# An audio tower on one NeuronCore: a new order of all five engines, with an opening and a closing of their own

## The chip, the cores and the metric

The kernel runs on one core of a Trainium2 chip, as one program with five engine streams: TensorE (PE in the profile), VectorE (DVE), ScalarE (ACT), GpSimd (POOL) and SyncE (SP), which issues all DMAs. The metric is the device time of one execution in microseconds (us), the median over runs.

## What is computed

```python
# tokens: x (32, 1, 10240), C = 128 channels, DMLP = 512
h = relu(cnorm(conv(x, w0, 10 taps, stride 5)))      # 2048 positions
h = relu(cnorm(conv(h, w1, 8 taps, stride 4)))       # 512
h = relu(cnorm(conv(h, w2, 4 taps, stride 2)))       # 256
h = relu(cnorm(conv(h, w3, 4 taps, stride 2)))       # 128
f = transpose(h)                                     # (32, 128 positions, 128 channels)
imp = sigmoid(mlp3(gelu(mlp2(gelu(mlp1(f)))))) + 1e-5
imp = imp / sum(imp) * 64;  cs = cumsum(imp)
d = shares of each position in 64 pools, from cs     # maximum(cs - n, 0), differences
h = relu(cnorm(transpose(einsum(d, f))))             # (32, 128, 64)
# attention over 128 rows of 64, only the upper half of each row's scores kept
h = h + softmax(s * (s >= 64th largest of s)) @ v @ W_out      # on layernorm(h)
# expert layers
h = h + ffn(layernorm(h))    # in -> 2 x (shared + routed expert + residual, relu) -> out
```

`cnorm` normalises over the channels and scales by channel. Each convolution and each MLP product is done as three matmuls (high x high, low x high and high x low parts of the operands) to keep float32 accuracy.

## The kernel before

**Tiling.** The 32 examples are worked on in eight groups g of four (GB = 4). The first stages of a group are done in two halves k of two examples. Matmuls take 128 x 128 weights and 512 columns wherever the shapes allow.

**Stages of a group.** SyncE loads x (`load_x`). TensorE's `quad_form`, VectorE's `quad_x`, TensorE's `var0`, VectorE's `root0` (an inverse square root in ten Newton steps, one waiting for the other) with `spread_0`, and TensorE's `spread0` give the scale for conv0's output norm ahead of conv0; `scale_x` applies it. `x_high` (ScalarE) and `x_low` (GpSimd) split the result, and `stack_x` (SyncE, nine DMAs for a half) stacks the parts for `conv0`. conv0 has eight phases t per half; for each, ScalarE takes the high part (`relu0`) and VectorE the low part (`low0`), out of PSUM banks pZ0 and pZ1 in turn. pZ1 is also the bank of quad_form, var0 and spread0. Then come conv1 (two outputs r of eight taps, in halves of four taps, so twelve matmuls for a half output), conv2 (one for each k), conv3 (one), and for each the norm: `squares` (ScalarE), `var` (TensorE, 128x1 matmuls), `eps` (VectorE), `rootn` (GpSimd), `spread` (TensorE, 128x128), `norm` (VectorE), `relu` (ScalarE), `high` and `low` and `pads` (GpSimd). After conv3 (norm 3): `mlp1`, `gelu1`, `mlp2`, `gelu2`, `sum_g2`, `mlp3`, `exp3`, `sigmoid`, `total`, `normalise`, `cumsum`, `overs`, `shares`, `copy_shares`, `f_transposes`, `centre_f`, `pool`, norm 4. Then attention: `ln1_stats`, `ln_root`, `ln1_apply`, `x_transposes`, `x_rows`, `queries`, `q_rows`, `scores`, `copy_scores`, eight rounds of `topk` and `mask` (VectorE), `exps`, `values`, `v_rows`, `e_transposes`, `e_rows`, `attend`, `add_attn`. Last the experts: `ln2_stats`, `ln2_apply`, `x2_transposes`, `ffn_in`, two times `ffn_layer` (one 512-column matmul and 16 of 64 columns), `ffn_out`, `result`, `store`. pT is the one PSUM bank for all of attention, the experts and f_transposes, so these take turns.

**What sets the order.** Nothing is scheduled by a tool when it runs: each engine executes its own list, written by hand as a function `body(i)` that is called for i from -1 to 11. `stage` gives each body the groups that are in flight: gb = i, gc = i - 1, gd = i - 2, ge = i - 3, gf = i - 4. conv0 and conv1 are of gc, conv2 and conv3 of gd, mlp1 (2, 3), mlp2 and the pooling of ge, the rest of attention and the experts of gf. Whatever group does not exist is skipped. Engines meet by semaphores alone. `after` in TensorE's list (L349) puts the waits for a buffer's readers.

```python
            def after(*readers):

                for semaphore, per, count, g in readers:
                    if g is not None:
                        pe.wait_ge(semaphore, g * per + count)
                        return
```

**Before the first body** the conv0 weights are made from vectors; the conv1 to conv3 weights are centred by `conv_means` and `conv_centre` (VectorE), rounded by `conv_high` (ScalarE) and their low parts taken by `conv_low` (GpSimd), in two halves n. `later_small` and `later_mlp` prepare attention, routing and MLP weights. `move_first`, `move_second` and `move_last` sum the shared expert into the routed ones through memory (`add_shared`).

## Time and profile before

| what | us |
|---|---|
| median of three runs | 862.43 |
| lowest and highest | 862.25, 864.88 |
| the profiled execution's own time | 859.45 |
| its span, first to last instruction | 857.6 |
| TensorE busy in it | 759.4 |
| VectorE, ScalarE, GpSimd busy | 480.8, 337.3, 276.0 |
| mean granted clock of TensorE | 0.887 of full speed |

The profiled execution is one of its own, and all rows below are of it. Times in it count from its first instruction. A line "idle before <- releaser" says how long the engine had been idle and which instruction's semaphore ended that. L348 is the helper `mm`, so nearly all matmuls have that line, and one goes by the names: `out<-in` are the tensors. A granted clock of 1.00 is 2.4 GHz, 0.50 is 1.2 GHz, and a mean between them is a mix in time of the two.

### The profile page before, as it was taken

How to read it: one execution, taken by the hardware profiler on the slowest of the kernel's cores; microseconds unless marked ns; L12 is line 12 of the kernel's file. 1: busy time of each engine (PE TensorE's matmuls, PEld its weight loads, DVE VectorE, ACT ScalarE, POOL GpSimd, SP SyncE). 2: the span in 40 equal slices, each digit the busy share in tenths (PEclk: the TensorE clock that was granted, in tenths of full speed). 3: DMA queues.
4: the chain of work that ended last, by engine and by line, in shares of the span. 5: the costliest groups of instructions: out<-in, count | busy, mean ns of one | idle time of the engine just before them, and what ended most of it. 6: DMA issues, size and time to landing. Idle time of an engine off the chain costs nothing. (4 is left out here: it accounts for less than half of the span.)

```text
span 857.6 us, 11579 instructions
## 1 busy us (share of the span) xinstructions
PE 759.4 (89%) x3785; PEld 614.1 (72%) x3785; DVE 480.8 (56%) x1709; ACT 337.3 (39%) x577; POOL 276.0 (32%) x393
## 2 busy tenths in 40 slices
PE   4389898999899999999999999999989998887826
PEld 2267677887787788787878788778877887765614
DVE  5245435354496535955594348764775376275270
ACT  1122324543355415444544425633563346233211
POOL 2213334441543224332533143424342344220100
PEclk9996899998999869999999679999999999677555
DMA  5010240210011002010201002000200010010100
GB/s 174 25 35 17 67 133 4 87 31 4 28 57 34 0 1 78 14 34 1 71 20 34 0 21 71 22 14 7 75 15 12 19 39 1 7 50 1 50 6 7
DMA packets 26860, 29.25 MB, mean 34 GB/s; under 512 B 7936, under 2 KB 20656, under 8 KB 26544
## 3 DMA queue, kind: packets, MB, share of 16 engines
q1 hardware_dynamic: 26800, 28.51, 11.1%
q8 instruction: 30, 0.49, 0.2%
q14 instruction: 30, 0.25, 0.1%
HBM read 16.57 MB, written 3.28 MB: 23 GB/s over the span
## 5 line engine op out<-in xcount | busy, mean ns | idle before, releaser
L348 PE MATMUL pA<-h,wch 128*128 128x512 f32 x640 | 217.7, 422 | 4.4 <-POOL h L1394 4.4
L348 PEld LDWEIGHTS pA<-h,wch 128*128 128x128 f32 x640 | 122.5, 197 | 38.1 <-issue 8.5
L348 PE MATMUL pA<-h,wcl 128*128 128x512 f32 x320 | 130.5, 408 | 0.0
L742 ACT ACTIVATE h<-pZ 128x512 fp32r<-128x512 f32 x128 | 74.8, 597 | 135.6 <-PE pZ L348 135.2
L1078 DVE SCALAR_TENSOR_TENSOR h<-pZ,h 128x512 fp32r<-128x512 f32 x128 | 86.0, 686 | 70.1 <-ACT h L742 68.9
L1390 POOL TENSOR_TENSOR rstd<-vare,cst 128x4 f32<-128x4 f32 (+1 forms) x64 | 62.4, 976 | 170.1 <-DVE vare L1085 170.1
L348 PE MATMUL pZ<-xst,w0s 101*128 101x512 f32 x128 | 66.2, 543 | 24.9 <-DVE h L1078 12.7
L348 PEld LDWEIGHTS pA<-h,wcl 128*128 128x128 f32 x320 | 62.7, 196 | 15.7
L742 ACT ACTIVATE y<-y,vec 128x512 f32<-128x512 f32 (+1 forms) x64 | 50.1, 785 | 58.7 <-DVE y L1090 58.7
L1394 POOL TENSOR_SCALAR h<-y 128x512 fp32r<-128x512 f32 x48 | 32.1, 669 | 114.5 <-ACT y L742 98.5
L1418 POOL TENSOR_TENSOR h<-y,h 128x512 fp32r<-128x512 f32 x48 | 60.3, 1263 | 1.5
L348 PEld LDWEIGHTS pZ<-xst,w0s 101*128 101x128 f32 x128 | 26.4, 216 | 42.7 <-DVE h L1078 21.1
L348 PE MATMUL pV<-cst,rstd 128*128 128x128 f32 x384 | 55.4, 291 | 0.6 <-DVE vare L1085 0.3
L348 PEld LDWEIGHTS pV<-cst,rstd 128*128 128x128 f32 x384 | 52.6, 205 | 4.0 <-POOL rstd L1390 0.9
L348 PEld LDWEIGHTS pV<-cst,sq 128*128 128x128 f32 x384 | 50.6, 197 | 4.9 <-ACT sq L742 2.2
L348 PE MATMUL pM<-g1h,m2h 128*128 128x512 f32 x128 | 52.8, 412 | 0.5 <-DVE g1l L1106 0.5
L742 ACT ACTIVATE g<-pM,vec 128x512 f32<-128x512 f32 x64 | 43.1, 685 | 25.6 <-PE pM L348 17.9
L348 PE MATMUL pM<-g1l,m2h 128*128 128x512 f32 x128 | 51.6, 403 | 0.0
L348 PE MATMUL pM<-g1h,m2l 128*128 128x512 f32 x128 | 51.5, 402 | 0.0
L1210 DVE MATCH_REPLACE8 swork<-top,swork 128x128 f32<-128x128 f32 x192 | 50.8, 275 | 0.0
L348 PE MATMUL pV<-cst,sq 128*128 128x1 f32 x384 | 47.9, 246 | 1.2 <-ACT sq L742 1.2
L1206 DVE MAX8 top<-swork 128x8 f32<-128x128 f32 x224 | 48.4, 277 | 0.0
(176 smaller groups left out, 1326.9 us busy)
## 6 DMA issues: line engine op xcount, KB each, us to landing
wr<-sums SPq DMA_DIRECT2D x64, 128.0 KB, 2.0
xst<-xh SPq DMA_DIRECT2D x64, 66.0 KB
xt<-in_x SPq DMA_DIRECT2D x16, 176.0 KB
xst<-xl SPq DMA_DIRECT2D x32, 66.0 KB
wr<-in_wr SPq DMA_DIRECT2D x2, 1024.0 KB, 5.6
sums<-wr SPq DMA_DIRECT2D x2, 1024.0 KB, 4.9
xst<-xh SPq DMA_DIRECT2D x32, 44.0 KB
g<-in_wconv SPq DMA_DIRECT2D x1, 1024.0 KB, 8.7
```

Of the source, the lines that this page charges most:

```text
L348: return nc.tensor.matmul(out, lhs, rhs, start=start, stop=stop)
L742: return nc.scalar.activation(out, in_, func, **k)
L1078: V.scalar_tensor_tensor(out=h0[:, 1, j, :, 1:1 + NW], in0=pZ[t % 2][:, :].rearrange("p (b w) -> p b w", b=2), scalar=0.0, in1=h0[:, 0, j, ...
L1206: V.max(top[:, b, :], src[:, b, :]).then_inc(s_top, 1)
L1210: V.match_replace(swork[:, b, :], top[:, b, :], src[:, b, :], NEG).then_inc(s_top, 1)
L1390: return G.tensor_tensor(out, in_, cst[:, HALF:HALF + in_.shape[1]], ALU.pow)
L1394: return G.tensor_scalar(out, in_, 1.0, 0.0, ALU.mult, ALU.add)
L1418: G.tensor_tensor(out, src, hi.bitcast(F32), ALU.subtract).then_inc(ns[n]["lo"], 1)
```

## The change

Each engine gets three functions: `opening()`, `body(i)` for i from 2 to 5 only, and `closing()`, which lists one by one what is left, from conv0(5, 0, 1) on TensorE. `stage` and `after` are gone; their waits are written out. All helpers that issue instructions stay as they are, line for line, and so do all buffers. What moves within a body:

- TensorE's body begins with conv0(gc, 0, 1); conv0(gb, 0, 0), var(1, 4 gc + 3) (the third norm-1 variance), mlp1(gd, 2) and x_transposes(ge) now close the body before. `queries`, `scores` and `values` are of gf instead of ge (queries, scores), so an attention group begins with the next body. `x_transposes` waits for the `result` of the group before. `ffn_out` stands before it.
- `cumsum` and `shares` stand further apart, conv3 stands before `pool`, and the short steps behind conv3 come in one run.
- VectorE runs all top-k rounds of gf in one body, between its other steps; `sigmoid`, `normalise` and `overs` follow the mask.
- ScalarE has all four `gelu2` ahead of `exp3` and `exps`. The list that results holds 17 loads of function tables, where the old one holds 31.
- SyncE issues `load_experts(gf)` behind stack_x(gc, 1), in the body in which they are used.
- The opening gives x_high(0, 0) the place ahead of the first `conv_high`, and the second `conv_high` and `conv_low` stand ahead of x_high(0, 1) and x_low(0, 1). `root0` stands ahead of `conv_means`.

The core of the diff, for SyncE, TensorE (body and the end of the closing part), ScalarE, VectorE and GpSimd:

```diff
             def body(i):
-                ga, gb, gc, gd, ge, gf, gg = (stage(i, s) for s in range(-1, 6))
-                if gc is not None:
-                    stack_x(gc, 1)
-                    if gc == 1:
-                        move_second()
-                if gb is not None:
-                    load_x(gb, 1)
-                if ga is not None:
-                    load_x(ga, 0)
-                if gb is not None:
-                    stack_x(gb, 0)
-                    if gb == 1:
-                        move_first()
-                    if gb == 2:
-                        move_last()
-                if ge is not None:
-                    load_experts(ge)
-                if gf is not None:
+                ga, gb, gc, gd, ge, gf, gg = (i - s for s in range(-1, 6))
+                stack_x(gc, 1)
+                if gc == 1:
+                    move_second()
+                if 0 <= gf < NG:
+                    load_experts(gf)
+                load_x(gb, 1)
+                load_x(ga, 0)
+                stack_x(gb, 0)
+                if gb == 2:
+                    move_last()
+                if 0 <= gf < NG:
                     store(gf)
 
-            for i in range(-1, 12):
...
@@ -555,185 +574,600 @@
...
             def body(i):
-                ga, gb, gc, gd, ge, gf, gg = (stage(i, s) for s in range(-1, 6))
-                if gc is not None:
-                    conv0(gc, 0, 0)
-                if ge is not None:
-                    after((s_g1, 4, 1, ge))
-                    mlp1(ge, 2)
-                if gd is not None:
-                    after((ns[1]["eps"], 4, 3, gd))
-                    var(1, 4 * gd + 4, 1)
-                if gc is not None:
-                    after((s_quadx, 2, 2, gc))
-                    conv0(gc, 0, 1)
...
                     f_transposes(ge)
-                if gc is not None:
-                    conv1(gc, 0, 1, range(0, 4))
-                if gd is not None:
-                    spread(2, 2 * gd + 2)
-                if ge is not None:
-                    total(ge)
-                if gc is not None:
-                    conv0(gc, 1, 0)
-                    after((s_quadx, 2, 1, gb))
-                    conv0(gc, 1, 1)
-                if ge is not None:
-                    cumsum(ge)
-                if gc is not None:
-                    conv1(gc, 0, 1, range(4, 8))
-                    after((s_h0l, 16, 9, gc))
-                    conv0(gc, 1, 2)
-                if ge is not None:
-                    shares(ge)
-                if gc is not None:
-                    var(1, 4 * gc + 1)
-                    after((s_h0l, 16, 10, gc))
-                    conv0(gc, 1, 3)
-                if gf is not None:
+                var(1, 4 * gc + 1)
+                if i >= 3:
+                    pe.wait_ge(s_wmat, ge + 1)
+                conv3(gd)
+                pe.wait_ge(ns[1]["eps"], 4 * gc + 1)
+                var(1, 4 * gc + 2, 1)
+                pe.wait_ge(s_h0l, 16 * gc + 11)
+                conv0(gc, 1, 4)
+                if 0 <= ge < NG:
+                    pool(ge)
+                if 0 <= gf < NG:
                     x2_transposes(gf)
-                if gc is not None:
-                    after((s_h0l, 16, 11, gc))
-                    conv0(gc, 1, 4)
-                if ge is not None:
-                    pool(ge)
-                if gf is not None:
+                pe.wait_ge(s_h0l, 16 * gc + 12)
+                conv0(gc, 1, 5)
+                pe.wait_ge(ns[1]["eps"], 4 * gc + 2)
+                spread(1, 4 * gc + 1)
+                var(3, gd + 1)
+                pe.wait_ge(s_h0l, 16 * gc + 13)
+                conv0(gc, 1, 6)
+                if 0 <= gf < NG:
                     ffn_in(gf)
-                if gc is not None:
-                    after((s_h0l, 16, 12, gc))
-                    conv0(gc, 1, 5)
-                    after((s_h0l, 16, 13, gc))
-                    conv0(gc, 1, 6)
-                if gd is not None:
-                    conv3(gd)
-                if ge is not None:
+                pe.wait_ge(s_h0l, 16 * gc + 14)
+                conv0(gc, 1, 7)
+                if 0 <= ge < NG:
                     var(4, ge + 1, blocks=2)
-                if gc is not None:
-                    var(1, 4 * gc + 2, 1)
-                if gf is not None:
+                pe.wait_ge(ns[1]["z"], 4 * gc + 1)
+                spread(1, 4 * gc + 2, 1)
+                spread(3, gd + 1)
+                pe.wait_ge(s_h0l, 16 * gc + 16)
+                var0(gb, 0)
+                if 0 <= gf < NG:
                     ffn_layer(gf, 0)
-                if gc is not None:
-                    after((s_h0l, 16, 14, gc))
-                    conv0(gc, 1, 7)
-                if ge is not None:
+                conv1(gc, 1, 0, range(0, 4))
+                if 0 <= ge < NG:
                     spread(4, ge + 1, blocks=2)
-                if gc is not None:
-                    after((ns[1]["eps"], 4, 2, gc))
-                    spread(1, 4 * gc + 1)
-                if gd is not None:
-                    var(3, gd + 1)
-                if gb is not None:
-                    after((s_h0l, 16, 16, gc))
-                    var0(gb, 0)
-                if gc is not None:
-                    conv1(gc, 1, 0, range(0, 4))
-                if gf is not None:
+                spread0(gb, 0)
+                conv1(gc, 1, 0, range(4, 8))
+                conv1(gc, 1, 1, range(0, 4))
+                pe.wait_ge(s_xs, 2 * gb + 1)
+                quad_form(gb, 1)
+                if 0 <= gf < NG:
                     ffn_layer(gf, 1)
-                if gb is not None:
-                    spread0(gb, 0)
-                if gc is not None:
-                    spread(1, 4 * gc + 2, 1)
-                if ge is not None:
-                    after((s_u, 3, 3, gf))
+                mlp1(gd, 0)
+                mlp1(gd, 1)
+                if 0 <= gf < NG:
+                    ffn_out(gf)
+                conv1(gc, 1, 1, range(4, 8))
+                var(1, 4 * gc + 3)
+                conv0(gb, 0, 0)
+                pe.wait_ge(s_g1, 4 * gd + 1)
+                mlp1(gd, 2)
+                if 0 <= ge < NG:
+                    if i >= 4:
+                        pe.wait_ge(s_res, gf + 1)
                     x_transposes(ge)
...
+                pool(7)
+                x2_transposes(6)
+                ffn_in(6)
+                var(4, 8, blocks=2)
+                ffn_layer(6, 0)
+                spread(4, 8, blocks=2)
+                ffn_layer(6, 1)
+                ffn_out(6)
+                pe.wait_ge(s_res, 7)
+                x_transposes(7)
+                queries(7)
+                scores(7)
+                pe.wait_ge(s_s, 8)
+                values(7)
+                e_transposes(7)
+                attend(7)
+                x2_transposes(7)
...
@@ -841,114 +1275,337 @@
...
+
+            def opening():
+                x_high(0, 0)
+                conv_high(0)
+                relu0(0, 0, 0)
+                relu0(0, 0, 1)
+                relu0(0, 0, 2)
+                relu0(0, 0, 3)
+                relu0(0, 0, 4)
+                relu0(0, 0, 5)
+                relu0(0, 0, 6)
+                relu0(0, 0, 7)
+                conv_high(1)
+                x_high(0, 1)
+                squares(1, 1, pA[0][:, :])
...
@@ -1238,147 +1895,436 @@
...
+                if 0 <= ge < NG:
+                    low1(ge, 3)
+                norm(1, 4 * gd + 3)
+                root0(gc, 1)
+                norm(1, 4 * gd + 4, 1)
+                spread_0(gc, 1)
+                if 0 <= gf < NG:
+                    topk(gf, 0)
+                low0(gc, 0, 4)
+                if 0 <= gf < NG:
+                    topk(gf, 1)
+                eps(2, 2 * gd + 1)
+                low0(gc, 0, 5)
+                if 0 <= gf < NG:
+                    topk(gf, 2)
+                if 0 <= ge < NG:
...
@@ -1491,73 +2437,226 @@
...
+            def opening():
+                x_low(0, 0)
+                conv_low(0)
+                pads0(0, 0)
+                conv_low(1)
+                x_low(0, 1)
+                rootn(1, 1)
...
```

Where the rows stand in the new order, at three places. First TensorE between conv3 and the next conv1, in a full iteration. Before, behind the last matmul of conv3 (`pM<-h`, of gd; `cst,sq` is var, `cst,rstd` is spread, `onehot,brs` and `ub,wr` are a layer, `cst,quad` is var0):

```order
L348 MATMUL pM<-cst,sq_0 128x1 x2
L348 MATMUL pV<-cst,sq_1 128x1 x4
L348 MATMUL pT<-onehot,brs 128x512
L348 MATMUL pT<-ub,wr 128x64 x8
L348 MATMUL pZ<-xst,w0s 128x512
L348 MATMUL pM<-cst,rstd_0 128x128 x2
L348 MATMUL pV<-cst,rstd_0 128x128 x4
L348 MATMUL pM<-cst,sq_0 128x1 x4
L348 MATMUL pZ<-cst,quad 128x8 x4
```

Now, from pool on (`wmat,ftc`; conv3 and one var and conv0 stand just ahead, and the first layer and then conv1 just behind):

```order
L374 MATMUL pM<-wmat,ftc 128x64 x4
L550 MATMUL pT<-cst,l2x 64x128 x4
L374 MATMUL pZ<-xst,w0s 128x512
L374 MATMUL pV<-cst,rstd_0 128x128 x4
L374 MATMUL pM<-cst,sq_0 128x1 x4
L374 MATMUL pZ<-xst,w0s 128x512
L374 MATMUL pT<-l2t,wi 128x512
L374 MATMUL pZ<-xst,w0s 128x512
L374 MATMUL pM<-cst,sq_0 128x1 x2
L374 MATMUL pV<-cst,rstd_1 128x128 x4
L374 MATMUL pM<-cst,rstd_0 128x128 x4
L374 MATMUL pZ<-cst,quad 128x8 x4
```

The transposes, pool, ffn_in and the conv0 phases that stood ahead of conv3 have moved behind it, to the var and spread steps; the first layer, which stood in their middle, ends the run.

Second TensorE near the end of the program, from the layers of group 6 (`ub,wr`) to attention of group 7 (`cst,lx` is x_transposes, `lxt,wqk` queries, `lxt,qT` scores, `wo,ub` ffn_out, `wvo,lxt` values). Before:

```order
L348 MATMUL pT<-onehot,brs 128x512
L348 MATMUL pT<-ub,wr 128x64 x8
L495 MATMUL pT<-cst,lx 64x128 x4
L348 MATMUL pT<-lxt,wqk 65x512
L348 MATMUL pT<-lxt,qT 128x128 x4
L348 MATMUL pT<-wo,ub 128x64 x4
L348 MATMUL pT<-wvo,lxt 128x64 x4
L518 MATMUL pT<-cst,swork 128x128 x4
```

Now:

```order
L374 MATMUL pT<-onehot,brs 128x512
L374 MATMUL pT<-ub,wr 128x64 x8
L374 MATMUL pT<-wo,ub 128x64 x4
L514 MATMUL pT<-cst,lx 64x128 x4
L374 MATMUL pT<-lxt,wqk 65x512
L374 MATMUL pT<-lxt,qT 128x128 x4
L374 MATMUL pT<-wvo,lxt 128x64 x4
L537 MATMUL pT<-cst,swork 128x128 x4
```

ffn_out of group 6 has moved ahead of x_transposes, queries and scores of group 7.

Third ScalarE at the very beginning (`wch<-g` is conv_high, `xh<-xs` is x_high, `h<-pZ` is relu0). Before:

```order
L742 ACTIVATE wch<-g 128x1024
L742 ACTIVATE xh<-xs 88x512
L742 ACTIVATE wch<-g 128x1024
L742 ACTIVATE h<-pZ 128x2x256 x6
L742 ACTIVATE xh<-xs 88x512
L742 ACTIVATE h<-pZ 128x2x256 x4
```

Now:

```order
L1176 ACTIVATE xh<-xs 88x512
L1176 ACTIVATE wch<-g 128x1024
L1176 ACTIVATE h<-pZ 128x2x256 x8
L1176 ACTIVATE wch<-g 128x1024
L1176 ACTIVATE xh<-xs 88x512
L1176 ACTIVATE y_0<-pA,cen 128x512
```

The second conv_high has moved from ahead of all relu0 to behind the first eight, and the second x_high stands behind it.

## Rows read from the trace of the kernel before

**Rows 1.** the page's first two parts (lines of TensorE and of its clock)

```profile
PE 759.4 (89%) x3785; PEld 614.1 (72%) x3785; DVE 480.8 (56%) x1709; ACT 337.3 (39%) x577; POOL 276.0 (32%) x393
...
PEclk9996899998999869999999679999999999677555
```

**Rows 2.** windows: length, busy (x) of PE, PEld, DVE, ACT, POOL; clock; DMA share, GB/s

```profile
90.90:161.30 70.40, 62.40 (x303) 49.91 (x304) 32.02 (x61) 26.12 (x42) 30.25 (x40) 0.90 0.24 76
161.30:241.10 79.80, 76.49 (x406) 63.53 (x404) 44.23 (x125) 34.16 (x56) 30.39 (x46) 0.96 0.09 28
241.10:338.60 97.50, 94.81 (x474) 77.50 (x473) 57.60 (x216) 42.14 (x73) 32.62 (x48) 0.88 0.10 29
338.60:425.60 87.00, 84.51 (x474) 70.24 (x473) 57.53 (x210) 41.51 (x72) 32.78 (x48) 0.98 0.10 30
...
610.30:697.30 87.00, 83.07 (x458) 68.94 (x457) 53.91 (x197) 41.50 (x72) 31.67 (x48) 0.98 0.10 28
```

**Rows 3.** the list of TensorE's waits, 241.1 to 697.3 us: total, times, longest

```profile
PE pM L348 <- DVE diff L1152: 6.0, 5, 1.4
PE pZ L348 <- DVE h L1078: 5.9, 5, 1.2
```

**Rows 4.** timeline of the over group, with GpSimd beside it and without: start, us

```profile
385.86 2.18 DVE L1150 TENSOR_SCALAR over<-cst,cums 128x65 f32<-128x65 f32 x4
...
386.52 1.31 POOL L1418 TENSOR_TENSOR h<-y,h 128x512 fp32r<-128x512 f32 x1
...
786.24 0.74 DVE L1150 TENSOR_SCALAR over<-cst,cums 128x65 f32<-128x65 f32 x4
```

**Rows 5.** timeline of TensorE at 489 us, and the window behind it

```profile
489.40 2.87 PE L348 MATMUL pT<-ub,wr 128*128 128x64 f32 x16
...
490.30:503.80 13.50, 13.50 (x51) 11.80 (x50) 5.62 (x26) 2.47 (x4) 3.66 (x8) 0.50 0.00 1
```

**Rows 6.** timeline of TensorE, short steps at full clock

```profile
391.83 1.12 PE L348 MATMUL pT<-l2t,wi 64*128 64x512 f32 x2
...
398.03 2.00 PE L348 MATMUL pT<-ub,wr 128*128 128x64 f32 x16
...
400.59 1.06 PE L348 MATMUL pV<-cst,rstd 128*128 128x128 f32 x8
401.49 0.95 PE L348 MATMUL pM<-cst,sq 128*128 128x1 f32 x8
```

**Rows 7.** timelines of the opening: VectorE, GpSimd, the DMA issues, TensorE

```profile
19.29 1.22 DVE L995 TENSOR_TENSOR g<-g,wc_mean 128x1024 f32<-128x1024 f32 x1
...
45.19 1.29 DVE L1078 SCALAR_TENSOR_TENSOR h<-pZ,h 128x512 fp32r<-128x512 f32 x2 [1.18 <-ACT h L742]
...
21.61 4.64 POOL L1489 TENSOR_TENSOR wcl<-g,wch 128x1024 fp32r<-128x1024 f32 x2
44.81 1.27 POOL L1399 TENSOR_TENSOR xl<-xs,xh 88x512 fp32r<-88x512 f32 x1 [18.57 <-ACT xh L742]
...
50.84 2.29 SPq L273 DMA_DIRECT2D xst<-xl  x3
...
57.65 0.63 PE L348 MATMUL pZ<-xst,w0s 101*128 101x512 f32 x2
```

**Rows 8.** timeline of VectorE: first top-k step and last step of the mask, group 6

```profile
756.33 0.87 DVE L1206 MAX8 top<-s 128x8 f32<-128x128 f32 x4 [4.41 <-ACT s L742]
...
774.59 0.17 DVE L1220 TENSOR_SCALAR nmax<-smax 128x4 f32<-128x4 f32 x1
```

**Rows 9.** timelines of TensorE: x_transposes of groups 5 to 7, and ffn_out

```profile
681.90 0.60 PE L495 MATMUL pT<-cst,lx 128*64 128x128 f32 x4
...
748.46 1.03 PE L495 MATMUL pT<-cst,lx 128*64 128x128 f32 x4 [1.00 <-DVE lx L1174]
...
804.60 1.06 PE L495 MATMUL pT<-cst,lx 128*64 128x128 f32 x4 [0.78 <-ACT ub L742]
...
811.76 1.97 PE L348 MATMUL pT<-wo,ub 128*128 128x64 f32 x8 [0.69 <-ACT s L742]
```

1824 lines of the change are left out of this document (1447 added, 377 removed).

## The prediction

> **What bounds the kernel now.** I read the page first: TensorE is busy for 759.4 us, 89% of the span [rows 1], so it sets the pace, and 98 us of idle time are the most that better order alone could take out of its waits. The second thing to see there is the granted clock: it dips at intervals all the way, and over the last slices it is at 0.5 to 0.7 of full speed. I therefore cut the span at TensorE's own work: an opening up to 90.9 us, seven iterations up to 697.3 us, where the last conv1 of the last group ends, and an ending of 160.3 us in which only the MLP and the attention of the last groups are left. (I name an iteration by its i, as the code does: i=2 is 90.9 to 161.3, i=8 is 610.3 to 697.3.)
>
> For each iteration [rows 2] the work that TensorE would have at full clock is length times granted clock, less its idle time. For i=5 that is 87.0 x 0.98 - 2.5 = 82.8 us, for i=4 97.5 x 0.88 - 2.7 = 83.1. i=6 and 7, not shown, repeat these two (97.5 and 87.2 us long). So a full iteration holds 83 us of work and takes 97.5 or 87 us. The same sum gives 55.4 for i=2, 73.3 for i=3 and 81.3 for i=8. All seven: 541.8 us of work in 606.4 us. Of the 64.6 us lost, 25.8 are idle and 38.8 are the half clock.
>
> The waits of TensorE in the full iterations [rows 3] have two main causes, each once per iteration: `shares` waits for VectorE's `diff`, and a `conv0` waits for the `low0` of the phase two before it. Both are waits of 1.2 to 1.4 us.
>
> **The change, part by part.** Nothing is computed anew; the sum is of waits and of clock.
>
> *Steady iterations, idle.* I followed the new order of all five engines through a full iteration, each step with the duration it has in the trace. `shares` now stands behind `attend` and half a conv1 instead of half a conv1 and one conv0: 0.9 and 2.8 us of TensorE work lie between `cumsum` and it. What it waits for is the copy, four `over` and `diff`. The `over` group took 2.18 us where GpSimd was working beside it and 0.74 us where it wasn't [rows 4], so the chain is 1.6 to 3.1 us, below 3.9 either way; that wait goes. The page "SBUF — State Buffer" of the Trainium skill, section "Who interferes with whom", says that VectorE and GpSimd block each other for whole instructions at their shared port; the two rows on `over` agree. By that rule, with one more 1.31 us GpSimd subtraction in the way, 0.5 us would come back per iteration, 3 us in all. The `conv0` wait goes too, since `low0` no longer has the Newton steps of `root0` just ahead of it where conv0(g,0,5) and (g,0,6) need it. What becomes late next is the pair mask and `exps`: the eight top-k rounds of 18.3 us with what stands between them [rows 8] run from about 11 us into the iteration to beyond 30, the mask ends about 36.6, the exponentials 38.5, and `e_transposes` stands at 38.2. I keep 0.8 us of idle per full iteration (below: 0; above: the 2.5 of now). For i=3 I take 1.2 and for i=2, which has little filler, 5 where it now has 8. All seven: 10 us.
>
> *Steady iterations, clock.* The falls to 1.2 GHz have two kinds of run-up. Some come with the `shares` wait. Others come with no idle time at all: at 489.4 us TensorE was in the routed layer without a wait, behind the short matmuls of var, and from 490.3 on it ran 13.5 us at 0.50, busy all the time [rows 5]. The change moves these short matmuls together. From the second var(1) behind conv3 to the next conv1 there is now one block: var, conv0, pool, x2_transposes, conv0, spread, var(3), conv0, ffn_in, conv0, var(4), two spreads, var0, the first layer. By the rows of such steps at full clock (ffn_in 1.12, a layer's 16 matmuls 2.00, spread 1.06, var 0.95, each about 0.15 less by the time to the next one [rows 6]) it is about 11.7 us, where conv3 now splits what were blocks of 6.5 and 7. So the new order removes one cause of falls and worsens the other. A block that stays at full clock costs nothing; one at half clock throughout costs 11.7 us more. The nearest row is the fall of 13.5 us, which cost 6.75. I take such a fall in somewhat under half the iterations, 3 us per iteration and 21 in all, against the 38.8 of now.
>
> Middle: 541.8 + 10 + 21 = 572.8 us, against 606.4, so 33.6 us less.
>
> *Opening.* ScalarE now does the second `conv_high` ahead of `x_high(0,1)`, and GpSimd the second `conv_low` ahead of `x_low(0,1)`. Before, xl of batch pair 1 was done at 46.1 us and the nine stacking DMAs issued by 53.1; TensorE came to conv0(0,1,0) at 57.65 without a wait [rows 7]. Now it hangs on: last low0 of pair 0 at 46.5 (45.19 and 1.29), means 1.4, centring 1.2, conv_high 1.06 (to 50.4 with the handovers), conv_low 2.3 (half of 4.64), x_low 1.27 (54.1), DMA issue 6.9 (46.17 to 53.13), landing about 1.4: 62.4. TensorE stands 4.8 us there, behind it everything of the opening; SyncE holds only loads for later groups behind that stack. Putting x_high(0,0) ahead of the first conv_high gives about 0.3 back, and `root0` ahead of `conv_means` another 0.5. I book +4. Below 0 it can't be worth, as a wait can only be absorbed; the upper end is 7, since `later_mlp` (4.6 us) now also ends later and spread0(1,0) waits for the `root0` behind it.
>
> *Ending.* x_transposes of group 5 stood at 681.9, that is 15.4 us ahead of the last conv1's end. The three attention chains then took 66.6, 56.1 and 53.0 us (to the span's end) [rows 9]. Now x_transposes(g) stands at an iteration's end, 2 us behind conv1, and waits for the result of the group before. Group 5's chain is now at its shortest some 58 us: less work shares TensorE with it, but it waits for 18 to 20 us of top-k and mask [rows 8]. Group 6's gets longer: ffn_out (1.97 at half clock) and result (0.4) are now inside, where queries and scores used to go first; copy_shares and centre_f come ahead of ln2, and the VectorE low1 steps are out. That is 56.1 + 1.7 = 57.8. The last one keeps 53.0 less 0.5. Sum: 2 + 58 + 57.8 + 52.5 = 170.3 against 160.3, so 10 us more (ends: 0 and 18).
>
> *Table loads.* ScalarE's function tables are loaded 17 times instead of 31, 1.28 us each. ScalarE is busy for 337 us, so I cost it at nothing.
>
> **Sum.** 90.9 + 4 + 572.8 + 170.3 = 838.0 us of span. The profiled execution took 859.45 us for a span of 857.6, so 839.9 against 859.45; the median of the three runs, 862.43, lies 3 us above the profiled one, so I give 841. A measurement of this kernel tells about 0.3%, 2.6 us, from no change.
>
> **The rivals.**
>
> *The clock holds.* The page "TensorE: Matmul & The Clock Gate", section "A second HAM failure mode: psum-queue depth-cycling", of the Trainium skill says that frequent short idles between groups of matmuls send the clock back and forth. By that rule the falls go with the waits. As a mechanism of this kernel: no `shares` wait, no fall, and 18 of my 21 us of clock are saved: 838 - 18 = 820 of span, 823. For it: both kinds of wait in rows 3 come as often as the iterations, and the falls mostly near them. Against it: the fall at 490.3 [rows 5]. Chance 0.17.
>
> *Slower: the block of short matmuls goes cold every time.* Place: between conv3 and conv1(g,1,0). If every iteration from i=3 to 8 loses 8 us there (one fall as in [rows 5], 6.75, and the start of the next), it is 5 x 6 = 30 us more than I book: 868 of span, 871. The point from which it decides is 6.5 us lost per iteration. For it: the block is longer than the one that fell. Against it: i=5 and 7 ran the old short blocks almost unharmed at 0.98. Chance 0.21.
>
> *Nothing gained on balance.* The distances are longer, but the ending and the opening take 14 us plus another 15, because the attention chains are now strictly one behind the other and TensorE is at half clock there (the last digits of rows 1). 855 to 865. Chance 0.12.
>
> My forecast, 828 to 852, has 0.50.
>
> **How the numbers follow.** Faster by over 0.3%: 0.50 + 0.17 + half of 0.12 = 0.73. Within 0.3%: 0.05. Slower: 0.22. The range 816 to 872 leaves out the worst of the slow case and an ending that is also short.
>
> **What would show it.** The `shares` and `conv0` waits gone from the list of TensorE's waits, and full iterations of 84 to 89 us instead of 87 and 97.5; a 5 us wait of conv0 on the xst DMAs near 57 us; the last conv1 about 665 us; x_transposes of groups 5, 6 and 7 about 57 us apart; half clock between conv3 and conv1 in some iterations and not in others. It is wrong if full iterations stay above 90 us, or if the ending stays at 160 us or less.

## The result

| | us |
|---|---|
| before, median | 862.34 (4 runs, 854.46 to 864.88) |
| changed, median | 812.36 (4 runs, 812.20 to 812.89) |
| ratio | 0.944, 95% interval 0.938 to 0.950 |
| span of the profiled executions | 857.6 before, 810.4 changed |
| mean granted clock | 0.887 before, 0.915 changed |

The forecast was 841 with a range of 816 to 872. The gain is 50 us and not 21, and the time lies below the range.

### The profile of the changed kernel

The page's first two parts, lines of TensorE and of its clock, to be read against [rows 1]:

```profile
PE 724.2 (89%) x3785; PEld 595.5 (73%) x3785; DVE 461.3 (57%) x1709; ACT 319.3 (39%) x563; POOL 284.5 (35%) x393
...
PEclk9997889999999999999999999999999997685555
```

The dips of the middle are gone from this line. What is left of half clock stands nearly all at the two ends. The windows of the same stages as in [rows 2], cut at the first conv0 of each group, here i=2 to 6 (i=7 repeats i=5), and the three stages of the ending (from the last conv1's end to x_transposes of group 6, from there to x_transposes of group 7, and from there to the span's end):

```profile
95.20:163.70 68.50, 61.97 (x303) 50.85 (x303) 30.19 (x59) 25.91 (x42) 29.51 (x40) 0.90 0.22 68
163.70:235.10 71.40, 70.79 (x392) 59.78 (x391) 36.66 (x96) 32.79 (x54) 30.76 (x45) 1.00 0.12 37
235.10:317.20 82.10, 82.10 (x475) 69.12 (x474) 54.02 (x209) 39.12 (x72) 34.02 (x48) 1.00 0.11 33
317.20:399.20 82.00, 82.00 (x474) 69.02 (x473) 54.02 (x209) 39.01 (x71) 34.03 (x48) 1.00 0.11 33
399.20:483.00 83.80, 83.80 (x475) 70.74 (x474) 53.12 (x209) 39.14 (x72) 34.03 (x48) 0.98 0.11 32
...
643.80:705.30 61.50, 58.08 (x289) 48.82 (x290) 35.41 (x162) 24.25 (x44) 23.20 (x30) 0.81 0.05 16
705.30:757.30 52.00, 40.22 (x168) 31.76 (x167) 31.67 (x151) 13.55 (x28) 6.46 (x8) 0.68 0.08 23
757.30:810.40 53.10, 23.98 (x82) 17.23 (x82) 19.56 (x113) 7.06 (x17) 1.71 (x2) 0.50 0.09 25
```

In a full iteration TensorE is busy all through: between 235.1 and 643.8 us the list of its waits is empty, where [rows 3] had 6.0 and 5.9 us of the two main ones. An iteration takes 82 us at full clock; in the kernel before it took 97.5 or 87. There is one fall in the full iterations, 3.4 us long, at 457.9 us (i=6), in the block behind conv3. In i=5 the block ran like this (window, then TensorE's timeline at its end):

```profile
368.70:380.20 11.50, 11.50 (x88) 10.09 (x87) 6.42 (x16) 5.87 (x11) 5.07 (x9) 1.00 0.01 1
...
378.40 2.00 PE L374 MATMUL pT<-ub,wr 128*128 128x64 f32 x16
```

The block is 11.5 us long, where 11.7 were forecast, and ran at full clock throughout: the 16 matmuls of a layer take 2.00 us here, 2.87 in the fall of [rows 5].

TensorE's timeline at conv0(0,1,0) and at x_transposes of the last group, with ScalarE's last exponential and e_transposes of i=5 between:

```profile
61.73 1.09 PE L374 MATMUL pZ<-xst,w0s 101*128 101x512 f32 x2 [3.48 <-DMA xst<-xl]
...
355.42 0.39 ACT L1176 ACTIVATE swork<-s,nmax 128x128 f32<-128x128 f32 x1
...
355.95 0.66 PE L537 MATMUL pT<-cst,swork 128*128 128x128 f32 x4
...
757.34 1.06 PE L514 MATMUL pT<-cst,lx 128*64 128x128 f32 x4 [0.57 <-DVE res L1895]
```

### Where the time went, against the sum

| stretch | before | forecast | changed |
|---|---|---|---|
| opening | 90.9 | 94.9 | 95.2 |
| i=2 to 8 | 606.4 | 572.8 | 548.6 |
| of it idle | 25.8 | 10 | 7.1 |
| of it half clock | 38.8 | 21 | 8.5 |
| of it work | 541.8 | 541.8 | 533.0 |
| ending | 160.3 | 170.3 | 166.6 |

Idle time is window less busy time. The clock's 8.5 are half of the falls in these iterations: 6.8, 3.4 and 3.4 us in i=2, among its waits, and the 3.4 at 457.9. A fall is a stretch at half clock, so it costs half its length: the full iterations lost 1.7 us by the clock. Of the 27.6 us by which the sum was too high, 12.5 are clock, 2.9 idle time, 8.8 work and 3.7 the ending, less 0.3 in the opening.

### The profile page after: what moved, and what is told of

Its sections match the earlier page's. It is cut to its first block and busy times, and to the rows that moved or that the text cites. A ratio compares the mean times of both kernels' runs of the same rounds, so it can differ in the third digit from the quotient of the medians.

```text
span 810.4 us, 11571 instructions
## 1 busy us (share of the span) xinstructions
PE 724.2 (89%) x3785; PEld 595.5 (73%) x3785; DVE 461.3 (57%) x1709; ACT 319.3 (39%) x563; POOL 284.5 (35%) x393
## 3 DMA queue, kind: packets, MB, share of 16 engines
q1 hardware_dynamic: 26800, 28.51, 11.7%
## 5 line engine op out<-in xcount | busy, mean ns | idle before, releaser
L374 PE MATMUL pA<-h,wch 128*128 128x512 f32 x640 | 215.1, 418 | 5.1 <-POOL h L2340 5.1
L2336 POOL TENSOR_TENSOR rstd<-vare,cst 128x4 f32<-128x4 f32 (+1 forms) x64 | 64.9, 1014 | 157.4 <-DVE vare L1742 157.4
L374 PE MATMUL pZ<-xst,w0s 101*128 101x512 f32 x128 | 60.3, 495 | 19.8 <-DMA xst<-xl 15.4
L374 PEld LDWEIGHTS pA<-h,wcl 128*128 128x128 f32 x320 | 62.3, 195 | 15.5
L2340 POOL TENSOR_SCALAR h<-y 128x512 fp32r<-128x512 f32 x48 | 30.3, 631 | 114.7 <-ACT y L1176 114.7
L2364 POOL TENSOR_TENSOR h<-y,h 128x512 fp32r<-128x512 f32 x48 | 66.4, 1384 | 2.4
L1176 ACT ACTIVATE g<-pM,vec 128x512 f32<-128x512 f32 x64 | 43.1, 684 | 38.8 <-PE pM L374 38.7
L1176 ACT ACTIVATE y<-pA,cen 128x512 f32<-128x512 f32 x48 | 32.8, 684 | 64.4 <-PE pA L374 63.2
L2336 POOL TENSOR_TENSOR lr<-lv,cst 128x4 f32<-128x4 f32 x16 | 16.3, 1017 | 98.2 <-DVE lv L1825 98.2
```

Of the source, the lines that this page charges most:

```text
L374: return nc.tensor.matmul(out, lhs, rhs, start=start, stop=stop)
L1176: return nc.scalar.activation(out, in_, func, **k)
L2336: return G.tensor_tensor(out, in_, cst[:, HALF:HALF + in_.shape[1]], ALU.pow)
L2340: return G.tensor_scalar(out, in_, 1.0, 0.0, ALU.mult, ALU.add)
L2364: G.tensor_tensor(out, src, hi.bitcast(F32), ALU.subtract).then_inc(ns[n]["lo"], 1)
```

## The experiments

Two theories stood at the start. One: TensorE's idle time, however short, brings its clock down, and the change gains by having none. The other: the order of wide matmuls (512 columns) and short ones (1 to 128 columns) does it, or luck of where they stand in time. Runs made together share their runs of the kernel before, whose medians were 861.3, 861.9, 859.8, 863.3 and 864.2. This table is of the four full iterations i=4 to 7 of each profiled execution, cut at the first conv0 of a group. Length times (1 less clock) is what the half clock cost.

| kernel | median | i=4 to 7 | idle | clock |
|---|---|---|---|---|
| before | 862.3 | 369.2 | 10.5 | 0.93 |
| changed | 812.4 | 329.9 | 0 | 0.99 |
| a_cum2 | 851.2 | 358.6 | 10.7 | 0.95 |
| a_cumfill | 832.9 | 348.1 | 1.8 | 0.98 |
| a_ft | 856.5 | 358.7 | 6.9 | 0.93 |
| a_short | 864.8 | 368.0 | 0 | 0.92 |
| a_short1 | 831.5 | 351.2 | 0 | 0.94 |
| a_dense | 827.4 | 339.3 | 0 | 0.99 |
| a_lay | 816.0 | 338.8 | 0.7 | 0.97 |
| b_sh | 848.1 | 359.1 | 8.1 | 0.95 |
| b_both | 847.4 | 354.9 | 10.6 | 0.97 |
| b_fill | 842.2 | 351.5 | 2.6 | 0.99 |
| b_fillrow | 854.9 | 357.6 | 2.9 | 1.00 |
| b_lay | 888.6 | 380.0 | 24.7 | 0.95 |
| b_mix | 868.1 | 366.4 | 11.3 | 0.94 |

### A wait put back, and filled

a_cum2, TensorE's list (cumsum's old place also ordered conv0(g,1,1) behind quad_x, so that wait is written out):

```diff
-                if 0 <= ge < NG:
-                    cumsum(ge)
-                if i <= 2:
-                    pe.wait_ge(s_quadx, 2 * gb + 1)
+                pe.wait_ge(s_quadx, 2 * gb + 1)
                 conv0(gc, 1, 1)
...
                 conv1(gc, 0, 1, range(4, 8))
+                if 0 <= ge < NG:
+                    cumsum(ge)
                 if 0 <= ge < NG:
                     shares(ge)
```

> The changed kernel with one edit: cumsum(g) stands directly ahead of shares(g), so that TensorE has nothing to do while the copy, the four over and diff run, about 1.8 to 3 us in each of the six full iterations. Main theory (idle time of one to three microseconds in a full iteration also brings the clock down): 12 to 18 us of idle and 15 to 35 us of half clock, 25 to 50 us slower, with full iterations of 86 to 92 us. Rival (the new order keeps the clock by the way its dense and short matmuls are laid out, whether or not there is a wait): the idle time alone, 12 to 18 us slower, granted clock still 1.00 in i=4, 5 and 7.

It cost 39 us. The list of TensorE's waits from 240.5 to 599.1 us, and the window of i=5:

```profile
PE pM L374 <- DVE diff L1810: 6.0, 4, 1.5
PE pZ L374 <- DVE h L1736: 4.8, 4, 1.2
...
328.90:417.40 88.50, 85.82 (x475) 71.74 (x474) 54.03 (x209) 39.33 (x72) 33.98 (x48) 0.96 0.10 31
```

The second wait is one that the edit brought with it: conv0(g,1,2) comes before its low0 while VectorE is still at `over`. In each of these four iterations a fall of 6.8 us begins within 3 us of one of the two, in two of them with more behind it. Then the same order with the waits filled, by 512-column matmuls whose result nobody reads (against a_cum2):

```diff
                     cumsum(ge)
                 if 0 <= ge < NG:
+                    warm(6, pM[0])
                     shares(ge)
+                    warm(4, pM[1])
                 pe.wait_ge(s_h0l, 16 * gc + 9)
                 conv0(gc, 1, 2)
```

> The kernel a_cum2 (cumsum directly ahead of shares, waits of 1.49 us and from i=5 on 1.19 us, 39 us slower than the changed kernel) with these two waits filled: six 512-column matmuls that nobody needs ahead of shares and four ahead of conv0(g,1,2), 0.235 us each, as long as the waits. The order of all needed work is that of a_cum2. Theory (it is TensorE's idle time that brings the clock down there): the clock holds, the falls near 209, 291, 380, 468, 560 and 649 us go, and the time is the changed kernel's plus 6 x 2.4 = 14 us, 824 to 830. Rival (the way in which a_cum2 orders its work costs the 39 us): 849 to 856.

18 us came back although TensorE now does 14 us more. The window of i=5 (TensorE's timeline of the filled places behind it):

```profile
325.00:412.10 87.10, 86.66 (x484) 72.46 (x484) 53.02 (x209) 39.30 (x72) 33.94 (x48) 0.98 0.11 31
...
371.41 1.63 PE L374 MATMUL pM<-m2h,wch 128*128 128x512 f32 x6
373.05 0.70 PE L374 MATMUL pM<-diff,cst 128*128 128x256 f32 x2
373.39 1.27 PE L374 MATMUL pM<-m2h,wch 128*128 128x512 f32 x4
```

No fall is left at the two places: the order of the needed work is that of a_cum2, the idle time is gone, and the clock is back. So the order of the needed work is not by itself what costs the 39 us. The fillers are wide matmuls, though, so this run takes idle time away and adds wide work in one. It did not come to the expected 824 to 830. Four falls of 3.4 us come later, with TensorE busy, inside the block of short matmuls and 11 to 17 us after a wait of 0.44 us that the fillers did not cover; at half their length they make the 7 us that are missing. The first theory had no place for those.

a_ft puts a wait inside that block:

```diff
-                if 0 <= ge < NG:
-                    f_transposes(ge)
...
+                if 0 <= ge < NG:
+                    f_transposes(ge)
                 if 0 <= ge < NG:
                     pool(ge)
```

(with centre_f on VectorE behind eps(1, 4g+10))

> The changed kernel with one edit: f_transposes(g) stands directly ahead of pool(g), and centre_f on VectorE behind eps(1, 4g+10), so that a wait of about 1.5 to 2 us lies inside the block of short matmuls between conv3 and the next conv1. Main theory: 10 to 12 us of idle and a fall of the clock in every full iteration, each 3.4 to 6.8 us of loss, 25 to 45 us slower. Rival (idle time alone counts): 10 to 12 us slower. Second rival (GpSimd's and VectorE's slack takes the wait in): within 3 us of the changed kernel.

It cost 44 us: 1.71 us of wait in each full iteration, and 0.93 of clock, some 24 us of half clock in the four. That is dearer than the longer pair of waits of a_cum2 (some 19 us of half clock). But the edit also takes the four transposes, 0.6 us of short matmuls, into the block, and the next runs show that such a length alone costs something. How much of the 44 us is the wait's place is not shown.

### Short matmuls without any wait

a_short and a_short1 differ in the 3, which is 1 in a_short1:

```diff
-                for b in range(blocks):
+                for b in [*range(blocks)] * (1 + 3 * (n == 1 and idx % 4 == 2 and idx > 4)):
```

> The changed kernel with work added and no wait: the four one-column matmuls of var(1, 4g+2) are issued four times and not once, at the start of the block of short matmuls behind conv3, in the groups 1 to 7. By the rows that is 3 x 0.81 = 2.4 us of work in each, 17 us in all. First theory (only idle time brings the clock down): 17 us slower, no fall in the full iterations. Second theory, from the falls in the first experiments that come with TensorE busy all through (short matmuls alone can bring it down, the block of the changed kernel is just not long enough): a fall of 3.4 to 13.7 us in nearly every full iteration, 30 to 60 us slower.

> As a_short, with the matmuls of var(1, 4g+2) issued twice and not four times: 0.8 us more per group and 5.7 us in all. a_short cost 52 us for 17 us of work, 5 us of half clock per group. If the loss grows in step with the length of the block: about 17 us slower than the changed kernel. If the changed kernel's block lies just short of where the falls begin: 20 to 40 us slower. If the edge lies further on: 6 us slower.

And the same amount of work as in a_short, but wide:

```diff
-                mm(pZ[t % 2][:, :], w0s[:, j % PT, :], xst[0:K0, j // PT, :]).then_inc(s_c0, 1)
+                for _ in range(1 + 10 * (g > 0 and k == 1 and t == 5)):
+                    m = mm(pZ[t % 2][:, :], w0s[:, j % PT, :], xst[0:K0, j // PT, :])
+                m.then_inc(s_c0, 1)
```

> The changed kernel with the same amount of work added at nearly the same place, in wide matmuls: conv0(g,1,5), a single 512-column matmul inside the block behind conv3, is issued eleven times, in the groups 1 to 7: 10 x 0.235 = 2.35 us each, 16.5 us in all. Both theories: 16 to 17 us slower and the clock at 1.00 in i=3 to 8, the fall at 458 us gone. If the clock falls here as well, then what counts is where the work stands in time, and not its kind.

The windows of the four full iterations, of a_short and then of a_dense, in that order:

```profile
249.10:617.10 368.00, 368.00 (x1985) 312.48 (x1985) 214.87 (x836) 156.78 (x281) 135.52 (x192) 0.92 0.10 29
```

```profile
241.90:581.20 339.30, 339.30 (x1930) 285.48 (x1930) 216.03 (x836) 156.64 (x281) 135.51 (x192) 0.99 0.11 32
```

Both are busy from end to end. The wide work cost what it is long (9.4 us in four iterations, 15 in all). One fall of 3.4 us stayed there, at 472 us; its expectation had it gone. The short work cost 52 us, of which 17 are work: 35 us of half clock with no idle time at all. The first theory, in the form "only idle time", has fallen. The kind of the work counts: in time the two doses are alike (12 one-column matmuls of 0.20 us by the rows, 10 wide ones of 0.235). The wide ones stand inside the block and so also part it; how much of the difference that makes was not tried. a_short1 cost 19 us by the median of its six executions for 5.7 us of work, but they lie between 821 and 839; by the three shortest alone it cost 12.5. The profiled one is the slowest (838.6), so its row in the table is its worst case. In it the single dose brings falls into every one of these iterations; the changed kernel stands close to where they begin.

a_lay moves the second layer to where it was before, with no work added:

```diff
                 conv1(gc, 1, 0, range(0, 4))
+                if 0 <= gf < NG:
+                    ffn_layer(gf, 1)
...
-                if 0 <= gf < NG:
-                    ffn_layer(gf, 1)
                 mlp1(gd, 0)
```

> The changed kernel with the second routed layer ffn_layer(g-3,1) (16 short matmuls, 2.0 us) at the place it has in the kernel before: behind the first half of conv1(g,1,0), that is 2.8 us behind the block of short matmuls. No work is added and no wait. Theory (short matmuls that stand close together bring the clock down though TensorE is never idle, and the changed kernel took this layer out of the neighbourhood of the others): falls in i=3 to 8, 10 to 40 us slower. Rival (2.8 us of wide matmuls between separate them well enough): within 3 us.

3.7 us slower: six short falls of 3.4 us between 160 and 640 us instead of one, the first behind a new wait of 0.65 us. It lies just outside both expectations. The kernel before itself moved by up to 4.4 us between the groups of runs, so that this layer stands apart is worth a little at most, and not the main thing.

### The kernel before, with its waits shortened, moved and filled

b_sh:

```diff
                     conv0(gc, 1, 2)
+                if gc is not None:
+                    var(1, 4 * gc + 1)
                 if ge is not None:
                     shares(ge)
                 if gc is not None:
-                    var(1, 4 * gc + 1)
```

> The kernel before with one edit: shares(g) stands behind var(1, 4g+9) and not ahead of it, so that 0.95 us more of TensorE work lies between cumsum and it. Main theory (the clock of the kernel before falls because of this wait, and each of the two short falls in i=4 and i=6 drags a second, busy one of 13.5 us behind it): the wait of 1.2 to 1.4 us shrinks to under 0.5, the falls near 292, 306, 477 and 490 us all go, and the time is 20 to 28 us shorter. Rival 1 (the wait's own idle time is all that it costs): 5 to 7 us shorter, the two falls of 13.5 us stay. Rival 2 (the order of the short matmuls makes the long falls): the 10 us falls go and the 13.5 us ones stay, about 15 us shorter.

13 us faster: less than the main theory said, near its second rival. The waits of 1.15 us became 0.36 (with one of 0.30 behind it), the 10.2 us falls went. Two busy falls of 13.7 us stayed, and now no other fall stands just ahead of them.

b_both, besides:

```diff
                     conv0(gc, 0, 5)
+                if ge is not None:
+                    after((s_g2, 4, 1, ge))
+                    mlp2(ge, 2)
+                if gc is not None:
                     after((s_h0l, 16, 5, gc))
                     conv0(gc, 0, 6)
-                if ge is not None:
-                    after((s_g2, 4, 1, ge))
-                    mlp2(ge, 2)
```

> The kernel before with shares(g) behind var(1, 4g+9), as in b_sh, and conv0(g,0,6) behind mlp2(g-2,2), so that low0 has 2.9 us more. The four or five waits of 1.2 us near 262, 354, 441, 528 and 620 us go, and with each the fall of 3.4 us right behind it: 10 to 15 us below b_sh, 24 to 30 below before. The two busy falls of 13.7 us (303 and 569 in b_sh) are in no wait's neighbourhood: they stay, one to three of them. If they go too, then waits 50 us away bring them about by where the later work comes to stand, and the middle comes near the changed kernel's 549 us.

It gained nothing over b_sh. The low0 wait went, and a wait of 1.63 us stood in its place one step on: spread0 now followed conv0(g,0,6) at once and waited for low0 behind two rounds of top-k (10.6 us idle in the table, 10.5 before). One busy fall of 13.7 us was left in the full iterations.

This run also shows that a wait need not bring a fall. Of the five such waits between 260 and 621 us, 1.45 to 1.65 us long, one had a fall behind it (at 441 us); behind the others, as behind this one, the clock stayed at 1.00 for 18 us and more:

```profile
533.40 1.11 PE L348 MATMUL pZ<-cst,rst0w 128*88 128x128 f32 x8 [1.64 <-DVE h L1079]
```

In the kernel before it is the same: of its ten waits of 1.0 to 1.25 us between 200 and 630 us, five had a fall within 4 us. With 10.5 and 10.6 us of idle time in the table, before has a clock of 0.93 and b_both 0.97. Which waits bring one down is open.

b_fill changes no order at all:

```diff
                     conv0(gc, 0, 5)
+                if ge is not None:
+                    after((s_g2, 4, 1, ge))
+                    warm(5)
+                if gc is not None:
                     after((s_h0l, 16, 5, gc))
                     conv0(gc, 0, 6)
...
                 if ge is not None:
+                    warm(5)
                     shares(ge)
```

> The kernel before in its own order, with its two waits per iteration filled: five 512-column matmuls that nobody needs ahead of shares(g) and five ahead of conv0(g,0,6), 1.2 us each where the waits are 1.15 to 1.4 us. Theory (TensorE's idle time makes the falls that stand at these waits): the falls near 207, 292, 357, 477 and 541 us go, and with less half clock of the iterations 15 to 25 us of the 862 go although the stretches are no shorter; busy falls of 10 to 14 us at the row of short matmuls behind conv3 may stay, one to three. Rival (the order makes them all): within 3 us of before, or slower by what the fillers overrun.

22 us faster than before (ratio 0.975, 0.972 to 0.979) with 8 x 10 x 0.235 = 19 us of matmuls added, most of them in time that was idle. TensorE's timeline at shares of i=6, where [rows 3] had a wait:

```profile
468.43 1.30 PE L348 MATMUL pM<-wch 128*128 128x512 f32 x5
469.74 0.70 PE L348 MATMUL pM<-diff,cst 128*128 128x256 f32 x2
```

So with the short waits filled, 20-odd us of the half clock of the kernel before are gone. What is left are busy falls in its row of short matmuls, and they are now 3.4 us long and not 13.7. To them speaks b_fillrow:

```diff
-                mm(pZ[t % 2][:, :], w0s[:, j % PT, :], xst[0:K0, j // PT, :]).then_inc(s_c0, 1)
+                for _ in range(1 + 10 * (g > 0 and k == 1 and t == 7)):
+                    m = mm(pZ[t % 2][:, :], w0s[:, j % PT, :], xst[0:K0, j // PT, :])
+                m.then_inc(s_c0, 1)
```

> b_fill, and conv0(g,1,7), the one wide matmul inside the row of short ones, issued eleven times in the groups 1 to 7: 2.35 us of wide work each, 16.5 us in all, no order changed. If the row of short matmuls makes the busy falls that b_fill still has, they go, each giving back 5 to 7 us: b_fill plus 16.5 less 5 to 7 for each busy fall of b_fill. If they stay, the row is not their cause in this kernel, and the time is b_fill plus 16.5.

12.6 us slower than b_fill for 16.5 of wide work; of b_fill's five falls between 214 and 660 us two were left (307 and 666). That points to the row as what makes them, and parting it mended three of the five in this execution. The 3.9 us that came back are 1.3 for each, and not the 5 to 7 expected: these falls are 3.4 us long and cost half of that. 3.9 us is also little beside the scatter of the two kernels (4 to 5 us each).

b_lay and b_mix changed the order around that row, on top of b_sh's edit, and told less (b_lay's diff first; x_transposes, queries, var(1, 4g+3), mlp1 and scores move with it):

```diff
-                if gf is not None:
-                    ffn_layer(gf, 1)
                 if gb is not None:
                     spread0(gb, 0)
                 if gc is not None:
                     spread(1, 4 * gc + 2, 1)
+                    conv1(gc, 1, 0, range(4, 8))
+                if gf is not None:
+                    ffn_layer(gf, 1)
...
                     queries(ge)
                 if gc is not None:
-                    conv1(gc, 1, 1, range(0, 4))
+                    var(1, 4 * gc + 3)
```

> The kernel b_sh with the same layer taken away from the block, as the changed kernel has it: conv1(g,1,0) whole behind var0, the layer behind it, x_transposes in the next conv1, scores about 2.6 us later. Theory: the busy falls of 13.7 us (two in the trace of b_sh) go, 8 to 16 us below b_sh's 848, so 832 to 840. Rival: they stay, and the time is that of b_sh within 3 us or above, by the later scores.

```diff
-                    conv3(gd)
+                    conv3(gd, 0)
...
                     conv0(gc, 1, 7)
+                if gf is not None:
+                    ffn_layer(gf, 0)
+                if gd is not None:
+                    conv3(gd, 1)
...
-                if gd is not None:
-                    var(3, gd + 1)
                 if gb is not None:
                     after((s_h0l, 16, 16, gc))
                     var0(gb, 0)
+                if gd is not None:
+                    var(3, gd + 1)
```

> The kernel b_sh with its long row of short matmuls parted by wide ones that are there anyway: half of conv3 (six 512-column matmuls, 1.4 us) behind ffn_layer(g,0) and not ahead of var(4), conv0(g,1,7) ahead of the layer, var0 ahead of var(3). No work is added, and no wait by the rows. Theory (the busy falls of 13.7 us in b_sh come from that row): they go, 834 to 842. Rival (they come from something else): b_sh's 848 within 3 us.

Both were slower than b_sh, by 40 and 20 us, by waits that I had not seen coming: in b_lay var(1, 4g+3) stood 2.53 us for ScalarE's square in each iteration, in b_mix var0 came up to 1.2 us before its low0. Falls of 13.7 us were gone in both, but falls of 3.4 and 6.8 us stood there instead, and with new idle time in the same places neither separates the causes.

### Both ends

a_open (ScalarE's list; on GpSimd x_low likewise ahead of pads0 and the second conv_low):

```diff
                 relu0(0, 0, 6)
+                x_high(0, 1)
                 relu0(0, 0, 7)
                 conv_high(1)
-                x_high(0, 1)
```

> The changed kernel with the opening's order of before at one place: x_high(0,1) on ScalarE ahead of the second conv_high, x_low(0,1) on GpSimd ahead of the second conv_low. The prediction's +4 us there says: conv0(0,1,0) no longer waits for its DMAs near 58 us (3.5 us of wait and 1.7 us of the fall behind it), 3.5 to 5 us faster. Rival (what moves forward there is taken back by the waits of conv1 and spread0 behind it): within 1 us.

807.1, 5.3 us faster than the changed kernel, a little more than expected: the booked +4 was real and could be had back.

a_tail (and on VectorE topk(7, 0) ahead of result(6)):

```diff
                 ffn_layer(6, 1)
-                ffn_out(6)
-                pe.wait_ge(s_res, 7)
+                pe.wait_ge(s_u, 21)
                 x_transposes(7)
                 queries(7)
                 scores(7)
                 pe.wait_ge(s_s, 8)
+                ffn_out(6)
+                pe.wait_ge(s_res, 7)
                 values(7)
```

> The changed kernel with x_transposes, queries and scores of the last group ahead of ffn_out(6), and result(6) behind the first top-k round of group 7. That takes ffn_out (1.97 us), the wait of 0.78 for its input, the wait of 0.57 for result and result itself (0.4) out of the last chain: 2.5 to 3.5 us faster, last chain about 50 us long (53.1 now). Rival (something else ended last at that place): within 1 us.

811.2, 1.2 us faster by the medians, below the 2.5 to 3.5 expected and no more than the scatter. In the last chain 13.47 us remain of a wait of 15.41 for the exponentials: 1.9 us gained there, and lost again in this execution to falls at 544 and 630 us.

a_best is both edits, and a_warm adds fillers to the waits of the last 85 us:

```diff
+                warm(52)
                 e_transposes(7)
+                warm(3)
                 attend(7)
+                warm(17)
                 x2_transposes(7)
```

> The two edits that made the changed kernel faster, together: x_high(0,1) and x_low(0,1) ahead in the opening (5.3 us alone) and the last group's scores ahead of ffn_out(6) (1.2 us alone by the medians, 2.0 in the trace of the ending). The places don't touch: 805 to 806 us.

> The kernel a_best with work added that nobody needs: 512-column matmuls into a bank that is free by then, in each wait of TensorE of the last 85 us (some 130, as many as fit in the wait by 0.235 us each). Theory (the half clock of the ending comes from its waits, as in the full iterations): the clock stays at 1.00 in most of the ending, where TensorE's own steps of 24 us in the last chain and some 25 in the one before take half: 8 to 20 us faster than a_best. Rival (the end is set by VectorE and the handovers, or the short matmuls between hold the clock down all the same): the same or up to 10 us slower, since the fillers at half clock take 0.43 us each and no longer fit.

804.8 and 793.1. From x_transposes(6) to (7) and from there to the end, a_best and then a_warm:

```profile
695.00:744.50 49.50, 38.60 (x160) 30.33 (x158) 31.71 (x150) 13.54 (x28) 6.86 (x9) 0.69 0.09 25
744.50:798.20 53.70, 25.96 (x90) 19.02 (x90) 19.99 (x114) 7.06 (x17) 1.71 (x2) 0.50 0.09 25
```

```profile
700.20:745.30 45.10, 40.53 (x199) 30.52 (x199) 31.35 (x150) 13.54 (x28) 6.46 (x9) 0.92 0.09 27
745.30:791.00 45.70, 41.49 (x182) 31.10 (x182) 20.01 (x114) 7.06 (x17) 1.73 (x2) 0.85 0.11 30
```

The last chain is 8.0 us shorter with TensorE 15.5 us longer at work, since every needed step in it runs at up to twice the speed. x_transposes(6) itself came 5 us later in a_warm, by falls at 535 and 685 us that are no part of the edit. Its expectation of 8 to 20 us holds (11.6), though the clock was not at 1.00 there but at 0.92 and 0.85.

a_warm2 also fills six waits of the first iterations (`warm(4)` to `warm(7)`), one at spread(2,16), and more at x_transposes(7):

> The kernel a_warm with fillers at seven more waits: six between 70 and 143 us (4 to 7 matmuls each, of the waits of 1.2 to 2.1 us there), one ahead of spread(2,16) near 667 us, and four more ahead of x_transposes of the last group. The half clock that a_warm still has in these places is some 27 us between 64 and 143, of which at most half can come back: 4 to 10 us faster than a_warm's 793. Rival (in the opening the fillers stand in front of work that is on time, or run at half clock and overrun their waits): 0 to 4 us slower.

786.1 (785.3 to 788.4), 7 us below a_warm, where 4 to 10 were expected, and the fastest: 0.915 of before, 0.910 to 0.921, and 26 us below the changed kernel. From conv0(1,0,0) to conv0(2,0,0) a_best took 69.6 us at 0.88, a_warm2 64.7 at 0.97.

## Why the prediction missed

*Opening* (+4): measured +4.3. conv0(0,1,0) waited 3.5 us for its DMAs, not 4.8; the place and the price were right, and a_open takes it back.

*Idle time of the middle* (10): measured 7.1, so 2.9 less, and the step held. Both waits of [rows 3] went, as the counted distances said. The one that I expected to come late did not: the last exponential ended at 355.8 us and e_transposes started at 355.95, next to no margin but no wait. The interference on `over` did not show either: the group took 0.74 us in all five full iterations. The page "SBUF — State Buffer" of the Trainium skill, section "Who interferes with whom", says that VectorE and GpSimd can block each other for a whole instruction at the port that they share. The changed kernel does not put that to the test: GpSimd's subtraction ran from 358.83 to 360.14 us (i=5), and `over` began at 360.01, as it ended.

*Clock of the middle* (21): the step that failed. It says "I take such a fall in somewhat under half the iterations, 3 us per iteration". Measured: 8.5 us, of which 1.7 in all full iterations together. With 8.5 in its place the forecast would have been 828.5, inside the range; the other 15 us by which the sum was too high are work, ending and idle time. The mechanism behind it is real: short matmuls alone bring the clock down (a_short), also in the kernel before (b_fillrow). Wrong was the reading of the fall at 490.3 us [rows 5] as a price of the block alone. It began 3.4 us behind the end of the fall of 10.2 us at 476.7, which the `shares` wait had brought. With the waits filled and nothing moved (b_fill), the busy falls of the same row shrank from 13.7 us to 3.4; with 0.36 us of the wait left (b_sh), two long ones were still there. So what stands ahead of the row and the row itself act together, and I had priced the block as if it kept its price without the waits. What stays open: the fillers are wide matmuls just ahead of the row, so b_fill and a_cumfill cannot tell "no idle time" from "more wide work close by". No run takes a wait away without either moving work or adding wide work. The rival "the clock holds" (823, chance 0.17) is what happened in the full iterations. Its reason, that the falls go with the waits alone, did not hold: four of the five full iterations stayed at full clock, but a_short shows that their block of short matmuls can bring the clock down without a wait. It too lies above 812, by the work, the idle time and group 6's chain.

The page "TensorE: Matmul & The Clock Gate" of the Trainium skill, section "A second HAM failure mode: psum-queue depth-cycling", on which that rival leaned, says that short idles between groups of matmuls make the clock go back and forth. The runs agree in a_cum2 against a_cumfill, 851 against 833. They also show waits of 1.65 us without a fall (b_both) and falls without idle time, a_short against a_dense, 865 against 827.

*Work of the middle* (541.8): measured 533.0. About 1.7 us are x_transposes, queries and scores of group 5, which now come behind the last conv1. Most of the rest is 82.0 us instead of 83 per full iteration at the same number of matmuls. A part of that stands right behind the waits: from the first matmul of `shares` to the next instruction it is 0.60 us in a_cum2, behind its wait (376.93 to 377.53), and 0.34 in a_cumfill, behind the fillers (373.05 to 373.39). What makes the rest is not settled.

*Ending* (+10): measured +6.3. x_transposes of group 5 came 0.7 us behind the last conv1 and not 2, and the chains took 60.7, 52.1 and 53.1 us against 58, 57.8 and 52.5. Group 6's was mis-sized: I added 1.7 us to the old 56.1, and it came out 4.0 below it. Which of its parts gave that was not tried.

*Table loads* at nothing: no run tests it alone. b_fill with all 31 loads has 0.99 of clock in the full iterations, and no wait for ScalarE there.

*What would show it:* of six signs three came: the waits gone, the wait on xst, half clock behind conv3 in some iterations (in one). Full iterations took 82 us and not 84 to 89, the last conv1 ended at 644 and not 665, and the x_transposes stood 60.7 and 52.1 us apart.

*From span to median:* by the prediction's own terms 839.9 and 3 us are 842.9 and not 841. That would have missed by 1.9 us more.

## What to carry to other kernels

Where TensorE is near 90% busy and its clock dips, price a wait of a microsecond by the falls that may stand behind it: here a microsecond of wait put back cost 1.7 us more in a_cum2 and 3.2 in a_ft (where short matmuls moved too), over many iterations, though a single wait often brings none. Look at rows of short matmuls too; wide matmuls between them left most of them at full clock here. In a tail that hangs on other engines, fillers sized to the waits shorten the chain itself. And count the distance for every instruction around the one that moves: four of seven orders that I tried in the middle brought waits of 0.9 to 2.5 us that I had not counted.

## What the runs showed of the hardware

A wait of 1.2 us can be enough for a fall (b_sh at 354 us, 1.20 us ahead of it), but is not always (b_sh at 441 us, 1.23 us and no fall), and 35 us of half clock came with no idle time at all in the full iterations (a_short). Executions of one kernel near that edge scatter by 2% (a_short1, 821 to 839; a_short, 856 to 871), and the granted clock goes with it: 0.914 in a_short1's shortest, 0.891 in its longest. The changed kernel's four lie within 0.1%. That is no sure sign of distance from the edge: a_best, which has no fall in these iterations of its profiled execution, scatters from 800 to 808.
